# An AdaLN attention and channel-mix block on 8 cores: 12 of 16 norm applications and all squares on ScalarE, the first modulation weights loaded from ScalarE's queue, and a new order of steps

**Profile.** One profiled execution on the slowest core, in us unless ns is written; L12 is line 12 of the kernel. 1 busy time (PEld: TensorE's weight loads), 2 busy tenths in 40 slices (PEclk: granted clock), 3 DMA queues, 4 the chain that ended last, 5 costly groups with the idle time before them and its releaser, 6 DMA issues.

```text
span 147.8 us, 3202 instructions; the slowest of 8 cores (144.8 to 147.8 us)
## 1 busy us (share of the span) xinstructions
PE 130.6 (88%) x1272; PEld 94.4 (64%) x1272; DVE 96.4 (65%) x177; ACT 75.6 (51%) x99; POOL 50.3 (34%) x80
## 2 busy tenths in 40 slices
PE   5055969999899999999998999999999999999690
PEld 1043848777667566766655666678676867888570
DVE  0458633698989778879778997737542158385723
ACT  7693144341114773179964557684897934405030
POOL 5138300100069661453041007494448060124110
PEclk9999999999999999999999999999999999999999
DMA  3999269690000699132000000000000001000111
GB/s 129 186 263 335 84 226 250 204 320 0 4 9 1 138 364 333 34 135 78 2 13 0 4 0 0 4 6 2 4 0 4 0 0 71 7 0 0 71 71 71
DMA packets 9582, 12.66 MB, mean 86 GB/s; under 512 B 856, under 2 KB 7136, under 8 KB 9440
## 3 DMA queue, kind: packets, MB, share of 16 engines
q1 hardware_dynamic: 9568, 12.46, 27.5%
HBM read 4.98 MB, written 1.05 MB: 41 GB/s over the span
## 4 chain that ended last, share of the span: by engine, by line
PE 76%; DVE 7%; DMA 6%; ACT 4%; issue 3%; SPq 2%; DVEq 0%; ACTq 0%
PE ring L539 18%; PE ring L432 12%; PE pv_bank L514 11%; PE ring L457 9%; PE ring L494 8%; DMA qk_sb<-k_w 6%; PE ring L563 5%; DVE rmax L773 3%; PE ring L523 3%; PE ring L469 2%; PE pv_bank L380 2%; PE ring L531 2%; ACT PT L635 1%; DVE rmax L765 1%; SPq L299 1%
## 5 line engine op out<-in xcount | busy, mean ns | idle before, releaser
L635 ACT ACTIVATE PT<-ring 128x1024 f32<-128x1024 f32 x40 | 39.4, 1027 | 11.9 <-PE ring L494 11.6
L773 DVE TENSOR_REDUCE rmax<-ring 128x2 f32<-128x768 f32 (+1 forms) x32 | 33.6, 1086 | 5.0 <-PE ring L469 4.7
L932 POOL TENSOR_SCALAR_AFFINE_SELECT PT<-PT 128x512 f32<-128x512 f32 (+1 forms) x24 | 18.8, 790 | 19.1 <-ACT PT L635 19.1
L457 PE MATMUL ring<-Ks,Qs 64*128 64x256 f32 (+3 forms) x128 | 20.9, 379 | 1.5 <-DVE rmax L765 0.4
L432 PE MATMUL ring<-hT,qk_sb 128*128 128x256 f32 x64 | 18.3, 444 | 2.7 <-DMA qk_sb<-k_w 1.6
L514 PE MATMUL pv_bank<-PT,Va 128*32 128x256 f32 (+1 forms) x384 | 20.0, 347 | 0.1
L494 PE MATMUL ring<-Qs,Ks 64*128 64x256 f32 (+1 forms) x192 | 18.8, 304 | 0.6 <-DVE rmax L773 0.4
L432 PEld LDWEIGHTS ring<-hT,qk_sb 128*128 128x128 f32 x64 | 13.8, 224 | 6.2 <-ACT hT L601 3.6
L938 POOL TENSOR_TENSOR rs<-nw,powers 128x2 f32<-128x2 f32 x8 | 5.8, 723 | 32.0 <-DVE nw L707 32.0
L494 PEld LDWEIGHTS ring<-Qs,Ks 64*128 64x128 f32 x192 | 13.2, 186 | 5.1 <-issue 2.7
L765 DVE TENSOR_REDUCE rmax<-ring 128x6 f32<-128x768 f32 x16 | 14.7, 951 | 1.4 <-PE ring L469 1.3
(11 more groups left out here) (82 smaller groups left out, 174.8 us busy)
## 6 DMA issues: line engine op xcount, KB each, us to landing
Ks<-post_area SPq DMA_DIRECT2D x12, 256.0 KB, 2.7
Qs<-post_area SPq DMA_DIRECT2D x12, 256.0 KB, 3.9
xin<-x SPq DMA_DIRECT2D x4, 256.0 KB, 7.2
late_sb<-late_w SPq DMA_DIRECT2D x4, 256.0 KB, 5.2
gated_w<-mod_w SPq DMA_DIRECT2D x1, 1024.0 KB, 11.4
out<-post_area SPq DMA_DIRECT2D x4, 256.0 KB, 2.0
mod_sb<-mod_w SPq DMA_DIRECT2D x1, 512.0 KB, 6.1
gate_sb<-gate_rows SPq DMA_DIRECT2D x2, 256.0 KB, 4.6
```

The source lines that it names most:

```text
L457: mm(ring[:, banks[par], at:at + w], Qs[b][rows, n, q * P:(q + 1) * P], Ks[b][rows, n, 0:w], start=(at == 0), stop=False, skip_group_check ...
L635: fn(PT[:, k % PT_PAIRS, :, :], pair(("score", s, o, v)), ACT.Exp, scale=SCALE).then_inc(taken["act"], 1)
L773: v.tensor_reduce(out=rmax[:, s, qh, n:H:PAIRS], in_=banks[:, :, 0:(qh + 3) * P], axis=AX.X, op=ALU.max)\
L932: g_.affine_select(out=part, in_=part, compare_op=ALU.is_ge, fill=0.0, base=0, pattern=[[0, 2], [0, heads], [1, P]], channel_multiplier=-1 ...
```

**Starting point.**

| | before |
|---|---|
| time, median of 3 runs | 149.3 us (149.0 to 149.76) |
| profiled execution, its own time | 149.57 us |
| its span (slowest core) | 147.8 us; cores 144.8 to 147.8 us |
| granted TensorE clock | 1.000 on all cores |
| TensorE (PE) busy | 130.6 us, 88% of the span |
| VectorE (DVE) busy | 96.4 us, 65% |
| ScalarE (ACT) busy | 75.6 us, 51% |
| GpSimd (POOL) busy | 50.3 us, 34% |
| chain of waits by engine | PE 76%, DVE 7%, DMA 6%, ACT 4%, issue 3% |

**Computes.**

```python
# x: (16, 512, 256); 16 heads of 16; c: (16, 256); wmod: (256, 1536)
mod = (silu(c) @ wmod).reshape(16, 6, 1, 256)
sa, ca, ga, sb, cb, gb = (mod[:, i] for i in range(6))
ga = (2 * (ga >= 0) - 1) * maximum(abs(ga), 0.25)     # gb alike
h = layernorm(x) * (1 + ca) + sa                      # over the last axis, eps 1e-5
qkv = h @ in_proj_weight.T                            # 16 heads, q / sqrt(16)
x = x + ga * (causal_softmax_attention(q, k, v) @ out_proj_weight.T)
h = layernorm(x) * (1 + cb) + sb
prev = h shifted down by one token, zero first
xr = mu_r * h + (1 - mu_r) * prev                     # xk alike with mu_k
out = sigmoid(xr @ W_r.T) * (square(relu(xk @ W_k.T)) @ W_v.T)
return x + gb * out
```

**Modification.** NORMS_ON_ACT names norms 2 to 7 of 8 (two tiles of 128 tokens each): for these VectorE computes only -mean * rstd (nm), and ScalarE applies the norm as an ACTIVATE with scale and bias. The squares, before on GpSimd (stages 0 and 1) and VectorE (2 and 3), follow the Relu on ScalarE. mod1 is loaded from ScalarE's queue ahead of its other work, and load 5 leaves the list. The second half of the kernel takes chunks in place of stages; CHUNKS gives one whole chunk of two tiles for each stage, so shapes are unchanged, but several shared semaphores become one for each chunk. SCHEDULE has a new order throughout; below are its first and last lines.

```diff
+CHUNKS = ((0, 0, 2), (1, 0, 2), (2, 0, 2), (3, 0, 2))
+NORMS = STAGES + len(CHUNKS)
+NORMS_ON_ACT = tuple(range(2, NORMS))
...
 SCHEDULE = """
-load 0; load 5; load 4; stats1 0 0; load 1; warm 0; fill 1 0; warm 1; load 9; warm 2; norm1 0 0; silu; load 7; warm 3;
-stats1 0 1; load 3; mod 0; mod_t 0; load 2; fill 0 0; fill 1 1; load 8; load 11; stats1 1 0; load 6; norm1 0 1;
-xn_t 0 0; stack 0 1 0; warm 4; proj 0 1 0; norm1 1 0; stack 0 0 0; proj 0 0 0; warm 5; xn_t 0 1; proj 0 0 1; xn_t 1 0;
-stats1 1 1; proj 0 1 1; proj 1 0 0; warm 6; max 0 0-1; norm1 1 1; max 0 2; proj 1 1 0; warm 7; xn_t 1 1; mod 1;
...
-square 0; score 3 0 4-6; out_proj 2; score 3 1 0-2; pv 3 0 0-1; stats2 2; score 3 1 3; mask 3 1; norm2 1-2;
-score 3 1 4-5; rec 0; score 3 1 6; xn2_t 1; value 0; pv 3 1 0; mix 1; finish 0; pv 3 1 1; xn2_t 2; head_t 3 0-1;
-rec 1; square 1; attn_t 3; mix 2; key 1; out_proj 3; stats2 3; norm2 3; square 2; finish 1; key 2; value 1; rec 2;
-xn2_t 3; mix 3; value 2; key 3; rec 3; square 3; value 3; finish 2-3
+warm 0; load 4; silu; stats1 0 0; warm 1; stats1 0 1; warm 2; norm1 0 0; warm 3-6; fill 1 0; load 0-1; load 3; mod 0;
+warm 7; xn_t 0 0; mod_t 0; norm1 0 1; warm 8; load 10; fill 0 0; xn_t 0 1; warm 9; proj 0 1 0; load 8; proj 0 0 0;
+load 2; load 7; stats1 1 0; fill 1 1; proj 0 1 1; stats1 1 1; load 9; values 0 0; proj 0 0 1; stack 0 1 0; values 0 1;
+norm1 1 0; fill 0 1; stack 0 0 0; stack 0 1 1; norm1 1 1; stack 0 0 1; max 0 0-2; warm 10; mask 0 0; xn_t 1 0;
+max 0 3-4; warm 11; xn_t 1 1; max 0 5-7; values 1 0; max 1 0-1; warm 12; max 1 2-3; proj 1 1 1; load 6; max 1 4-5;
...
+score 3 1 3-4; mix 0; score 3 1 5; out_proj 2; mask 3 1; score 3 1 6; norm2 1; key 0; pv 3 1 0; stats2 2; pv 3 1 1;
+xn2_t 1; head_t 3 0-1; rec 0; attn_t 3; norm2 2; mix 1; value 0; out_proj 3; key 1; xn2_t 2; finish 0; rec 1;
+stats2 3; finish 1; norm2 3; mix 2; value 1; xn2_t 3; key 2; rec 2; mix 3; value 2; finish 2; key 3; rec 3; value 3;
+finish 3
 """
...
         def _(act):
             fn = nc.scalar.activation
+            act.dma_start(mod1_sb[:, :, :], mod1_w).then_inc(mod1_loaded, 16)
...
-            def key(s):
-                bankt, took = full_bank("key", s)
-                if s > 0:
-                    act.wait_ge(filled, PLAN[("value", s - 1)][1])
-                fn(ka.rearrange("p c q -> p (c q)"), bankt[:, :], ACT.Relu).then_inc(took, 1)
+            def key(c):
+                cols, _, n = chunk(c)[3:]
+                bankt, took = full_bank("key", c)
+                if c > 0:
+                    act.wait_ge(filled, PLAN[("value", last_user(c))][1])
+                fn(ka[:, :, cols], bankt[:, 0:EC * n].rearrange("p (e q) -> p e q", e=EC), ACT.Relu).then_inc(took, 1)
+                act.wait_ge(taken["act"], PLAN[("key", c)][2][1])
+                fn(ka[:, :, cols], ka[:, :, cols], ACT.Square).then_inc(squared[c], 1)
...
+            def normalize(dst, src, m, ready):
+                act.wait_ge(nm_ready[m], 1)
+                for t in range(src.shape[1]):
+                    fn(dst[:, t, :], src[:, t, :], ACT.Identity, bias=nm[:, m, t:t + 1], scale=rs[:, m, t:t + 1]).then_inc(ready, 1)
...
         def _(dve):
...
             def normalize(dst, src, m, ready):
                 dve.wait_ge(rstd_ready[m], 1)
-                for t in range(2):
+                if m in NORMS_ON_ACT:
+                    nt = src.shape[1]
+                    v.scalar_tensor_tensor(out=nm[:, m, 0:nt], in0=mv[:, m, 0:nt, 0], scalar=-1.0, in1=rs[:, m, 0:nt],
+                                           op0=ALU.mult, op1=ALU.mult).then_inc(nm_ready[m], 1)
+                    return
+                for t in range(src.shape[1]):
                     v.tensor_scalar(dst[:, t, :], src[:, t, :], mv[:, m, t, 0:1], rs[:, m, t:t + 1], ALU.subtract, ALU.mult)\
                         .then_inc(ready, 1)
...
-            def square(s):
-                if s in DVE_MIX:
-                    squares(dve, v, s)
```

More of the change, by code:

```diff
@@ L60 @@
[L60 to L69, removed]
@@ new lines @@
+values 1 1; score 1 1 5; max 3 8; score 1 1 6; mask 2 1; attn_t 0; max 3 9; score 2 0 0-2; max 3 10; pv 1 1 0;
+max 3 11-13; pv 1 1 1; max 3 14; score 2 1 0; max 3 15; score 2 1 1; pv 2 0 0; max_t 3; pv 2 0 1; score 2 1 2;
+head_t 1 0-1; out_proj 0; attn_t 1; score 3 0 0-1; stats2 0; pv 2 1 0-1; score 3 0 2-4; norm2 0; head_t 2 0-1;
+out_proj 1; mask 3 0; stats2 1; score 3 0 5-6; score 3 1 0; xn2_t 0; score 3 1 1-2; pv 3 0 0-1; attn_t 2;
+score 3 1 3-4; mix 0; score 3 1 5; out_proj 2; mask 3 1; score 3 1 6; norm2 1; key 0; pv 3 1 0; stats2 2; pv 3 1 1;
@@ L237, in adaln_attention_channel_mix_kernel @@
         rec_ready = sem("rec_ready")
-        diff_done, mixed, squared = sem("diff_done"), sem("mixed"), sem("squared")
-        out_added = sem("out_added")
+        mixed = sem("mixed")
+        diff_done = [sem(f"diff{c}_done") for c in range(len(CHUNKS))]
+        squared = [sem(f"square{c}_done") for c in range(len(CHUNKS))]
+        out_added = [sem(f"out{c}_added") for c in range(len(CHUNKS))]
         out_stored = [sem(f"out{k}_stored") for k in range(2)]
@@ L268, in pv_before, with chunk, tiles_of, last_user @@
                     return pv_index(s, of, 1) + 1
[L270 to L274, removed]
+        def chunk(c):
+            s, t0, nt = CHUNKS[c]
+            b, j = divmod(s, 2)
+            return b, slice(2 * j + t0, 2 * j + t0 + nt), slice(t0, t0 + nt), slice(t0 * P, (t0 + nt) * P), j * JQ + t0 * P, nt * P
+        def tiles_of(m):
+            return 2 if m < STAGES else CHUNKS[m - STAGES][2]
+        def last_user(c):
+            return c - 1 - CHUNKS[c][1]
+        def difference(e, eng, c):
+            cols, at, n = chunk(c)[3:]
+            by, k = PLAN[("xn2_t", c)][2]
+            e.wait_ge(taken[by], k)
             e.wait_ge(h2_zero, 1)
-            if s == 0:
-                for n in range(STAGES):
+            if c == 0:
+                for k in range(STAGES):
                     for which in range(2):
-                        e.wait_ge(stack_loaded[n][which], STACK)
+                        e.wait_ge(stack_loaded[k][which], STACK)
             else:
[L282 to L290, removed]
+                e.wait_ge(mixed, 2 * (last_user(c) + 1))
+            eng.tensor_tensor(dif[:, :, cols], h2[:, :, 1 + at:1 + at + n], h2[:, :, at:at + n], ALU.subtract)\
+                .then_inc(diff_done[c], 1)
         @block.sync
@@ L350, in gate_load, with finish @@
                         .then_inc(gate_loaded, 16)
[L352 to L355, removed]
+            def finish(c):
+                b, tiles, part = chunk(c)[:3]
+                slot = CHUNKS[c][0] % 2
+                sp.wait_ge(out_added[c], 1)
+                sp.dma_start(out[b, :, tiles, :], y[slot][:, part, :]).then_inc(out_stored[slot], 16)
             run({"load": load, "stack": stack, "max_t": max_t, "gate": gate, "gate_load": gate_load, "finish": finish})
             for k in range(2):
-                sp.wait_ge(out_stored[k], 16 * STAGES // 2)
+                sp.wait_ge(out_stored[k], 16 * sum(stage % 2 == k for stage, _, _ in CHUNKS))
         @block.tensor
@@ L535, in token_product @@
             def token_product(bankt, actT, w):
-                for t in range(2):
+                for t in range(actT.shape[2] // P):
                     for c in range(EC):
@@ L541, in token_product, with out_proj @@
                 return last
[L543 to L554, removed]
+            def out_proj(c):
+                b, _, _, cols, _, _ = chunk(c)
+                bankt = free_bank(("out_proj", c))
+                wait_taken("attn_t", c)
+                pe.wait_ge(gates_folded, 2 * b + 2)
+                token_product(bankt, aT[:, :, cols], og_sb[:, b, :, :]).then_inc(filled, 1)
@@ L555, in xn2_t @@
+            def xn2_t(c):
+                bankt = free_bank(("xn2_t", c))
+                st_, t0, nt = CHUNKS[c]
+                for t in range(nt):
+                    pe.wait_ge(xn2_ready[c], t + 1)
+                    for e in range(EC):
+                        last = transpose(bankt[:, (e * nt + t) * P:(e * nt + t + 1) * P], xn2[:, t0 + t, e * P:(e + 1) * P],
                                          ident[:, :])
                 last.then_inc(filled, 1)
-            def key(s):
-                bankt = free_bank(("key", s))
-                pe.wait_ge(mixed, 2 * s + 1)
+            def key(c):
+                cols, _, n = chunk(c)[3:]
+                bankt = free_bank(("key", c))
+                pe.wait_ge(mixed, 2 * c + 1)
@@ L561, in key @@
                 for co in range(EC):
-                    for c in range(EC):
-                        last = mm(bankt[:, co * JQ:(co + 1) * JQ], k_sb[:, c, co * P:(co + 1) * P], xk[:, c, :],
-                                  start=(c == 0), stop=(c == EC - 1))
+                    for e in range(EC):
+                        last = mm(bankt[:, co * n:(co + 1) * n], k_sb[:, e, co * P:(co + 1) * P], xk[:, e, cols],
```

(133 more changed lines are left out.)

95 lines of the change are left out of this document (43 added, 52 removed).

**Outcome.** The edit cost 8.8% of the run time.

| | before | changed |
|---|---|---|
| time, median (lowest to highest), 4 runs each | 149.22 us (149.0 to 149.76) | 163.97 us (161.27 to 164.4) |
| ratio, 95% interval | | 1.088 (1.074 to 1.103) |
| profiled execution, its own time; span | 149.57; 147.8 us | 164.28; 162.4 us |
| spans of the cores | 144.8 to 147.8 us | 156.7 to 162.4 us |
| mean granted TensorE clock of the cores | 1.000 | 0.817 to 0.840 |

Ratios in this document leave out executions in which one die ran over 1% longer than the other at a lower clock, or which took over 1.5% more than the fastest of their kernel; here that is two of the four, and by the medians of all four the ratio is 1.099.

A forecast was written before the change was run, and what follows sets the result against it. The prediction took TensorE to set the time, with gains only ahead of the first projection and at the end: 149.3 - 1.8 - 1.2 + 0.6 = 146.9 us, range 144.7 to 149.5.

The forecast's parts named there:

- TensorE sets the time: From 13.3 to 122 us TensorE is busy 105.4 of 108.7 us; ScalarE's and VectorE's loads count only where TensorE waits.
- Start: Ahead of the first projection: 0.5 MB less before the key weights that release it, counted as minus 1.8 us.
- At no cost: After the first projections: two values products move up to fill the wait for the stacked operands, no cost counted.
- End: Last key product: key 2, rec 2 and value 2 fill TensorE's 1.27 us wait for mix 3, minus 1.2 us.
- Middle: From 81 to 122 us: norms on ScalarE wait in program order and can hold up exponentials, plus 0.6 us.
- The other side: Norms heading ScalarE's queue delay exponentials, masks and pv products 1.2 us in each quarter: 151.1 us; slower had 0.12.

The follow-up runs named there:

- the kernels with zeros: Changed kernel, and the same with first-batch-row projections issued three times, ScalarE writing zeros for the first normed activations: 145.51 us and 160.16 us.

**Why the prediction was wrong.**

**The cause of the measured outcome.** The forecast was 146.9 us, 144.7 to 149.5; measured were 163.97 us. In that measurement all eight cores had a mean granted TensorE clock of 0.80 to 0.84 in every run. In the profiled one it fell from 1.00 to 0.81 at 21.5 to 23.4 us, during the fifth or sixth full-array product in a row, and stayed there to the end. As TensorE sets the time nearly throughout, the time follows the clock: on the slowest core its busy time rose from 130.6 to 151.2 us for 1,272 matmuls, and the spans from the 141.0 to 143.3 us which the same kernel has at full clock to 156.7 to 160.0 us, 162.4 us on the core that also spent 10 us at 0.50. With the clock near 1.00 the unedited change took 145.3 us on one chip and 145.6 us on another, 0.972 and 0.973 of the kernel before.

**The step that failed** is the one that was never written as a term: every product of the sum was priced at the duration it had before. "TensorE sets the time" was right, and it is why the miss was large. The price of a product is a property of the run too: eight matmuls took 1.73 us ahead of the fall and 2.10 us behind it.

**What made the clock fall** is not shown. Three versions of the changed kernel were run on a further chip (chip 7), where the kernel before kept 0.99 to 1.00 on all cores in ten of thirteen runs. With ScalarE's second fill, which writes a constant pattern into Ks for 3.7 us, moved ahead of the projections (147.03 us) all eight cores still fell to 0.81, and so they did with the three matmuls on zeros ahead of the projections left out (147.45 us); so neither is needed for the fall. With the two values products moved out of the run, so that four projections stand in a row, two of eight cores fell to 0.81, four went to 0.50 for some 3 us and two kept 1.00 (149.35 us): there the length of the run seems to matter, on the evidence of one profiled execution. On another chip (chip 6) it did not: with every projection of the first batch row issued three times, fourteen products in a row, no core fell. Nor did any in the profiled runs of the unedited change on the two chips where it was repeated. Why the low clock lasted to the end in the first measurement and for 4.7 to 15.1 us in the first two of those versions stays open. So does whether it hangs on the chip or on the moment, as the chip of the first measurement is not recorded and the unedited change was never run on chip 7, and whether the data matter: the kernels with zeros ran where real data had no fall either. With the old order and the rest of the change the clock kept 0.994 to 1.000, but on a chip where the new order has no fall at the start, so it does not settle whether the order is the cause.

The Trainium skill, in "TensorE: Matmul & The Clock Gate", Part 1, Seeing it yourself, puts a clock of 13/16, 0.8125, on a peak-current limiter that takes a whole die once three of its cores run dense matmuls, and holds it while the load lasts. Of the fall itself the level agrees (0.81), and in the first measurement all four cores of each die fell. The rest does not agree: by that rule the kernel before would be at 0.81 as well, and it ran at 1.00 with all eight cores busy for over 100 us. With the fill moved ahead the low clock ended near 37 us with TensorE busy for 5.70 of 6 us just before. And it was not always the whole die, as in one run of the unedited change (160.42 us) two cores of a die had 0.832 and the other two 0.97 and 1.00. The same page of the Trainium skill says that zeroed inputs run unthrottled, which no run here shows.

**Start: minus 1.8 us, from 0.5 MB less ahead of the key weights.** The mechanism was wrong. The key weights do land earlier (issued at 3.3 us and landed after 9.1, at about 12.4 us, in place of 13.2), but they no longer release the first projection. It starts at 14.0 us, not at 11.5: x lands at 7.7 us in place of 3.6, and statistics, norm, transposes and the modulation stand between it and the projection. The prediction counted the bytes of mod1, on ScalarE's own queue, against the key weights and not against x. With the whole change but the old order, x is issued first as before, and still the statistics on it begin at 5.6 to 8.8 us on the eight cores, in place of 3.6 to 3.8; on the slowest core the first projection starts at 15.97 us, 2.6 us late. In the Trainium skill, "DMA: Bandwidth & Descriptors", Queues, rings and completion order, each DMA engine serves its queues in turn. The traces agree in that 512 KB on the second queue delay the first 256 KB on the other, by 5.2 us on the slowest core. On that core x takes 8.0 us from issue to landing in place of 2.8. Two queues in turn would about double the 2.8 us (an estimate from that number), so taking turns does not explain all of it.

**"At no cost": two values products into the wait for the stacked operands.** No cost, right, but no gain was counted either, and here the start gained. In the kernel before, the stretch from the first projection to the first product for the row maxima takes 14.6 us for five products, in the changed kernel at full clock 11.5 us for six. Two projections at the head of it take 4.71 in place of 6.75 us (2.0 us), a wait of 1.1 us for the transposed activations is gone, and the transposes that caused it now lie ahead of the first projection, in time that was idle anyway. With one product more done (1.7 us), that is 4.8 us. Against it stand the 0.7 us by which the first projection starts later and one set of transposes (0.4 us) that now follows behind the stretch, so some 3.7 us are left. TensorE's idle time up to 36 us says the same: it fell from 9.7 to 6.1 us. With the two products moved back behind the first maxima the time was 149.35 us, against 147.0 and 147.5 us for the two versions with the values early, though some of that is the clock, which fell to 0.50 in the gap.

**End: minus 1.2 us** from more products ahead of the last key. Right: the 1.27 us idle ahead of the last key product are gone, in the slow measurement as well as at full clock.

**Middle: plus 0.6 us** for ScalarE's norms. The size is right in the new order: from 36 to 122 us TensorE is busy for 83.30 us at full clock where it was 83.86 before. That the norms are the reason is not shown; the waits that the trace names there are for VectorE's maxima and ScalarE's exponentials. In the old order the norms and squares on ScalarE, the second queue and the chunks together made the kernel 2.5% slower (153.4 us), so what was changed beside the order pays only with the new order.

**The other side** was named as norms that block ScalarE, 151.1 us. The time did end on that side, by another mechanism.

At full clock the sum is off by 1.6 us (145.3 against 146.9), with a start of 1.8 where some 3.7 us were gained. That 145.3 lies inside the range is in part luck: the largest term had the right sign for a wrong reason.

**What to carry to other kernels.**

Where TensorE is busy for nine tenths of the span, look at the granted clock of each core, and at where it changes, ahead of any other line, and run a kernel again, on another chip if possible, before its time is believed or explained: the same instructions took 145.3 and 164.0 us here. A transfer put on a second queue can take from what was first on the other one, as x did here; ask what waits for that one. A comparison by starts of products shows a gain, or its absence, that busy times hide: count the products done by a milestone.

**What the runs showed of the hardware.**

- Beside the levels 1.00 and 0.50 (2.4 and 1.2 GHz) the records show a third, 0.81. On chip 7 it came in the profiled executions of three kernels at 22 to 25 us, in two of them on all eight cores, where it went after 4.7 to 15.1 us; in the first measurement it stayed for some 135 us.
- The length of the short fall was the same on neighbours: 15.1 us on all of cores 0 to 3 in two kernels, 6.3 us on cores 4 and 5 and 4.7 us on cores 6 and 7 in the first of them, 5.3 and 6.1 us in the second.
- The kernel before was not immune to low clocks: on chip 6 one of its seven runs had one die at 0.83 to 0.84 and took 168.9 us, and on chip 7 three of thirteen had one die at 0.90 to 0.95 and took 153.8 to 159.6 us.
- A recorded clock of 1.00 can hide half speed. In the kernel before sixteen matmuls of a first pair of projections took 6.75 us, against 3.46 us for sixteen later on, at a recorded 1.00. In the changed kernel some cores record that half speed: core 1 of the execution at 145.3 us, after 4.5 us in which TensorE waited for the norm:

```profile
8.00:12.00 4.00, 1.78 (x7) 1.11 (x7) 2.94 (x15) 0.30 (x1) 2.93 (x8) 0.50 0.80 265
12.00:16.00 4.00, 4.00 (x15) 3.39 (x16) 3.35 (x5) 1.79 (x5) 3.31 (x8) 0.65 0.00 2
16.00:20.00 4.00, 4.00 (x20) 3.54 (x19) 2.79 (x7) 2.87 (x4) 0.00 (x0) 1.00 0.52 173
```

- At 0.81 not all matmuls slow down alike. On the seven cores that had 0.81 alone TensorE's busy time was 145.8 to 148.2 us, against 129.4 to 130.6 us at full clock, 12 to 14% more core by core, and not the 23% of the clock's ratio. The first 21 to 23 us were at 1.00, and of the rest a full-array product grew by 21% (1.73 to 2.10 us), while the small bf16 matmuls of the mask had a mean duration of 205 ns on core 4 in place of 195.
